# Linear attention and expert layer: scores by 32x64 tiles, exp ahead of the clamp, weight stream behind the first input

**Trace summary.** The page is one execution under the profiler, slowest core; times in us unless marked ns, Lnnn a source line. Parts: engine busy times, 40 slices in busy tenths (PEclk is TensorE's granted clock), DMA queues, the critical chain, the costliest instruction groups (busy, mean ns, idle before and its releaser), DMA issues.

```text
span 78.8 us, 2063 instructions; the slowest of 8 cores (78.0 to 78.8 us)
## 1 busy us (share of the span) xinstructions
PE 71.3 (90%) x669; PEld 66.7 (85%) x669; DVE 45.9 (58%) x115; ACT 35.8 (45%) x72; POOL 37.2 (47%) x54
## 2 busy tenths in 40 slices
PE   2999899989799996999999999999999999999900
PEld 1278887879699894999999999999999999999900
DVE  0006575136598988999996163647765555673170
ACT  4119774147798613960504415543345333218040
POOL 4991264979999970495054261466644300000000
PEclk9999999999999999999999999999999999999999
DMA  0833999999999999994000000000000000000002
GB/s 0 228 73 26 299 249 296 309 316 320 278 321 339 334 318 310 327 382 189 11 0 0 0 0 8 0 0 4 0 0 0 0 8 0 0 0 0 0 0 67
DMA packets 4041, 9.88 MB, mean 125 GB/s; under 512 B 448, under 2 KB 832, under 8 KB 4032
## 3 DMA queue, kind: packets, MB, share of 16 engines
q1 hardware_dynamic: 3888, 9.70, 39.7%
q10 hardware_dynamic: 144, 0.07, 0.3%
HBM read 9.64 MB, written 0.13 MB: 124 GB/s over the span
## 4 chain that ended last, share of the span: by engine, by line
PE 77%; DVE 9%; issue 6%; ACT 4%; DVEq 1%; ACTq 0%
PE bank L759 25%; PE bank L749 12%; PE bank L753 11%; PE bank L750 11%; PE bank L623 3%; PE bank L598 2%; PE bank L591 2%; PE bank L659 2%; PE bank L650 1%; PE bank L643 1%; PE bank L705 1%; PE bank L667 1%; DVE yo L575 1%; PE bank L603 1%; DVE choice L515 1%
## 5 line engine op out<-in xcount | busy, mean ns | idle before, releaser
L277 POOL TENSOR_TENSOR wl<-raw,wh 128x512 fp32r<-128x512 f32 x21 | 26.8, 1289 | 18.5 <-ACT wh L356 17.3
L362 ACT ACTIVATE sil<-bank 128x512 f32<-128x512 f32 x23 | 13.6, 597 | 26.2 <-PE bank L753 25.9
L749 PE MATMUL bank<-x1h,wh 128*128 128x256 f32 x84 | 25.2, 300 | 0.2 <-DVE hid L466 0.2
L753 PE MATMUL bank<-x1l,wh 128*128 128x256 f32 x84 | 23.7, 282 | 0.0
L750 PE MATMUL bank<-x1h,wl 128*128 128x256 f32 x84 | 23.6, 281 | 0.0
L759 PE MATMUL bank<-raw,hid 128*128 128x128 f32 x184 | 22.9, 275 | 0.0
L759 PEld LDWEIGHTS bank<-raw,hid 128*128 128x128 f32 x184 | 21.8, 191 | 0.0
L749 PEld LDWEIGHTS bank<-x1h,wh 128*128 128x128 f32 x84 | 15.9, 189 | 0.5 <-issue 0.4
L468 DVE TENSOR_TENSOR bank<-bank,sil 128x512 f32<-128x512 f32 x14 | 9.8, 698 | 10.7 <-ACT sil L362 10.7
L750 PEld LDWEIGHTS bank<-x1h,wl 128*128 128x128 f32 x84 | 15.9, 189 | 0.0
L753 PEld LDWEIGHTS bank<-x1l,wh 128*128 128x128 f32 x84 | 15.8, 188 | 0.0
(11 more groups left out here) (127 smaller groups left out, 73.0 us busy)
## 6 DMA issues: line engine op xcount, KB each, us to landing
raw<-w_units SPq DMA_DIRECT2D x23, 384.0 KB, 14.1
in_a<-a_in SPq DMA_DIRECT2D x1, 259.0 KB, 3.0
in_b<-b_in SPq DMA_DIRECT2D x1, 256.0 KB, 4.0
in_router<-router_in SPq DMA_DIRECT2D x1, 64.0 KB, 3.8
out<-yo SPq DMA_DIRECT2D x1, 64.0 KB, 1.6
out<-yo ACTq DMA_DIRECT2D x1, 64.0 KB, 1.6
```

The costliest lines, as they stand in the source:

```text
L277: G.tensor_tensor(wl[:, u % W_SLOTS, :], raw[:, u, 0:GU], wh[:, u % W_SLOTS, :].bitcast(f32), ALU.subtract).then_inc(s_wl, 1)
L362: S.activation(sil[:, u % SIL_SLOTS, :], gbank(u), ACT.Silu).then_inc(s_sil, 1)
L749: mm(own, big, x1h[:, :], start=True, stop=False, skip_group_check=True)
L753: last = mm(own, big, x1l[:, :], start=False, stop=True, skip_group_check=True)
```

**Timings so far.**

| | us |
|---|---|
| median of 3 runs (lowest to highest) | 80.56 (80.25 to 80.69) |
| the profiled execution's own time | 80.62 |
| its span on core 1, the slowest (all cores 78.0 to 78.8) | 78.8 |
| PE busy | 71.3 (90%) |
| DVE, ACT, POOL busy | 45.9, 35.8, 37.2 |

**Task.**

```python
# linear attention, 16 heads of 8, chunks of 32 tokens
q = (elu(q) + 1.0) * scale
k = elu(k) + 1.0
def step(carry, inp):
    attn = einsum('bhld,bhmd->bhlm', qi, ki) * causal
    num = einsum('bhlm,bhme->bhle', attn, vi) + einsum('bhld,bhde->bhle', qi, S)
    den = attn.sum(-1) + einsum('bhld,bhd->bhl', qi, Z)
    S = S + einsum('bhmd,bhme->bhde', ki, vi); Z = Z + ki.sum(axis=2)
out = (num / maximum(den, 1e-06)) @ W_out.T
x = layernorm(x + out)
# expert layer, 64 experts of width 88, two shared ones, 8 chosen per token
x = layernorm(x + sum_e rw[t, e] * down_e(silu(gate_e(x)) * up_e(x)) + shared(x))
```

**Patch.** Queries and keys each go through exp directly from PSUM; VectorE then clamps the result at one and takes the larger of it and the value plus one. Before, ScalarE took relu of the negative ahead of exp. The queries are now expanded by head (qx) in place of the keys. A score matmul has the 64 keys of a chunk as 64 output partitions, those of even chunks on the lower half and of odd chunks on the upper, and two heads' queries as 128 moving columns. A value product contracts 64 partitions, one head and one chunk at a time, into a PSUM tile for each chunk parity. The denominator's clamp and the scale move into the division. SyncE starts the weight stream when a_in has landed, not b_in. Constants move from GpSimd to VectorE, and some work changes its order behind the output projection. The column `low` (one on the lower 64 partitions) is added to a_in.

```diff
-            sp.wait_ge(s_in_b, 16)
+            sp.wait_ge(s_in_a, 16)
...
+            pool.wait_ge(s_fq, 1)
+            G.tensor_scalar(qx[:, 3, :], fq[:, :], in_a[:, A_HMASK + 3:A_HMASK + 4], None, ALU.mult)\
+                .then_inc(s_qxp, 1)
 
             def values(t):
 
-                for c in range(2):
-                    for n in range(2):
-                        dst = vx[HALF * n:HALF * n + HALF, 2 * t + c].rearrange("p g r (m d) -> p g (r m) d", d=HD)
-                        src = vt[HALF * c:HALF * c + HALF, t, 0:E].rearrange("p (g r m d) -> p g r m d", g=QUADS,
-                                                                            r=PAIRS, d=HD)
-                        if 4 * t + 2 * c + n:
-                            pool.wait_ge(s_vx, 4 * t + 2 * c + n)
-                        G.tensor_copy(dst[:, :, n:n + (HQ + 2) + 1:HQ + 2, :], src[:, :, :, n, :]).then_inc(s_vx, 1)
-
-            after("vx")
+                G.tensor_copy(vx[:, t].rearrange("p g m (k d) -> p g (m k) d", d=HD)[:, :, 0:HQ * HQ:HQ + 1, :],
+                              vt[:, t, 0:E].rearrange("p (g m d) -> p g m d", g=QUADS, d=HD)).then_inc(s_vx, 1)
+
+            pool.wait_ge(s_set, SET["vx"])
             pool.wait_ge(s_vt, 1)
             values(0)
             values(1)
...
+            act.wait_ge(s_q, 1)
+            S.activation(eq[:, :], qb, ACT.Exp).then_inc(s_eq, 1)
             act.wait_ge(s_k, 1)
-            S.activation(nk[:, :], kb, ACT.Relu, scale=-1.0).then_inc(s_nk, 1)
-            act.wait_ge(s_nk, 1)
-            S.activation(ek[:, :], nk[:, :], ACT.Exp, scale=-1.0).then_inc(s_ek, 1)
-            act.wait_ge(s_q, 1)
-            S.activation(nq[:, :], qb, ACT.Relu, scale=-1.0).then_inc(s_nq, 1)
-            act.wait_ge(s_nq, 1)
-            S.activation(eq[:, :], nq[:, :], ACT.Exp, scale=-1.0).then_inc(s_eq, 1)
+            S.activation(ek[:, :], kb, ACT.Exp).then_inc(s_ek, 1)
             act.wait_ge(s_prek, 1)
-            S.activation(npk[:, :, :].rearrange("p c k -> p (c k)"), prekb, ACT.Relu, scale=-1.0).then_inc(s_npk, 1)
-            act.wait_ge(s_fk, 1)
-            for h in range(PAIRS, HQ):
-                S.activation(kx[:, :, h, :], fk[:, :].rearrange("p (c k) -> p c k", k=HALF), ACT.Copy,
-                             scale=in_a[:, A_HMASK + h:A_HMASK + h + 1]).then_inc(s_kxb, 1)
-            act.wait_ge(s_npk, 1)
-            S.activation(epk[:, :, :], npk[:, :, :], ACT.Exp, scale=-1.0).then_inc(s_epk, 1)
+            S.activation(epk[:, :], prekb, ACT.Exp).then_inc(s_epk, 1)
+            act.wait_ge(s_fq, 1)
+            for m in (1, 2):
+                S.activation(qx[:, m, :], fq[:, :], ACT.Copy, scale=in_a[:, A_HMASK + m:A_HMASK + m + 1])\
+                    .then_inc(s_qxa, 1)
             act.wait_ge(s_val, 1)
             S.activation(vt[:, :, 0:E], valb.rearrange("p (c k) -> p c k", k=E), ACT.Copy).then_inc(s_vt, 1)
+
+            def allowed(t):
+                S.activation(att[:, 0:2, t].rearrange("p g m q -> p g (m q)"),
+                             bank[:, 4:6, 2 * P * t:2 * P * t + 2 * P], ACT.Relu).then_inc(s_att_a, 1)
+
+            act.wait_ge(s_score, 1)
+            allowed(0)
             act.wait_ge(s_kt, 1)
-            S.activation(kw[:, :, :].rearrange("p n k -> p (n k)"), kwb, ACT.Copy).then_inc(s_kw, 1)
-
-            def allowed(t, banks):
-                S.activation(att[:, banks, 2 * t:2 * t + 2].rearrange("p g c r k -> p g (c r k)"),
-                             bank[:, 4 + banks.start:4 + banks.stop, 2 * P * t:2 * P * t + 2 * P], ACT.Relu,
-                             scale=SCALE).then_inc(s_att_a, 1)
-
-            act.wait_ge(s_score, 1)
-            allowed(0, slice(0, 2))
-            allowed(1, slice(0, 2))
-            act.wait_ge(s_att_v, 1)
-            allowed(1, slice(2, 4))
-
-            for t in range(TILES):
-                own = slice(P * t, P * t + P)
-                act.wait_ge(s_dmax, t + 1)
-                S.activation(lnd[:, own], dmax[:, own], ACT.Ln).then_inc(s_lnd, 1)
-                act.wait_ge(s_lnd, t + 1)
-                S.activation(rd[:, own], lnd[:, own], ACT.Exp, scale=-1.0).then_inc(s_rd, 1)
+            S.activation(kw[:, 0:2, :].rearrange("p n k -> p (n k)"), kwb[:, 0:2 * P], ACT.Copy).then_inc(s_kw, 1)
+            S.activation(kw[:, 2:4, :].rearrange("p n k -> p (n k)"), kwb[:, P:3 * P], ACT.Copy, scale=low)\
+                .then_inc(s_kw, 1)
+            allowed(1)
+
+            act.wait_ge(s_den, 1)
+            S.activation(lnd[:, :], denb, ACT.Ln).then_inc(s_lnd, 1)
+            act.wait_ge(s_lnd, 1)
+            S.activation(rd[:, :], lnd[:, :], ACT.Exp, scale=-1.0).then_inc(s_rd, 1)
...
+            V.memset(ones[:, :], 1.0).then_inc(s_set, 1)
+            V.memset(vx[:, :, :, :, :], 0.0).then_inc(s_set, 1)
+            V.memset(mean[:, :], 1.0 / E).then_inc(s_set, 1)
+
+            def feature(f, m, b):
+                return V.scalar_tensor_tensor(f, b, 1.0, m, ALU.add, ALU.max)
+
+            def below_one(m, e):
+                return V.tensor_scalar(m, e, 1.0, None, ALU.min)
+
+            dve.wait_ge(s_eq, 1)
+            below_one(mq[:, :], eq[:, :]).then_inc(s_mq, 1)
+            dve.wait_ge(s_mq, 1)
+            feature(fq[:, :], mq[:, :], qb).then_inc(s_fq, 1)
             dve.wait_ge(s_ek, 1)
-            V.scalar_tensor_tensor(fk[:, :], kb, 0.0, ek[:, :], ALU.max, ALU.add).then_inc(s_fk, 1)
-            dve.wait_ge(s_in_a, 16)
+            below_one(mk[:, :], ek[:, :]).then_inc(s_mk, 1)
+            dve.wait_ge(s_mk, 1)
+            feature(fk[:, :], mk[:, :], kb).then_inc(s_fk, 1)
+            dve.wait_ge(s_fq, 1)
+            V.tensor_scalar(qx[:, 0, :], fq[:, :], in_a[:, A_HMASK:A_HMASK + 1], None, ALU.mult).then_inc(s_qxv, 1)
+            dve.wait_ge(s_epk, 1)
+            below_one(mpk[:, :], epk[:, :]).then_inc(s_mpk, 1)
+            dve.wait_ge(s_mpk, 1)
+            feature(pk[:, :, :].rearrange("p c k -> p (c k)"), mpk[:, :], prekb).then_inc(s_pk, 1)
             dve.wait_ge(s_fk, 1)
-            V.tensor_tensor(kx[:, :, 0:PAIRS, :],
-                            fk[:, :].rearrange("p (c k) -> p c k", k=HALF).unsqueeze(2)
-                            .to_broadcast([P, CHUNKS, PAIRS, HALF]),
-                            in_a[:, A_HMASK:A_HMASK + PAIRS].unsqueeze(1).unsqueeze(3)
-                            .to_broadcast([P, CHUNKS, PAIRS, HALF]), ALU.mult).then_inc(s_kxa, 1)
-            dve.wait_ge(s_eq, 1)
-            V.scalar_tensor_tensor(fq[:, :], qb, 0.0, eq[:, :], ALU.max, ALU.add).then_inc(s_fq, 1)
-            dve.wait_ge(s_made, MADE["ones"])
+            dve.wait_ge(s_set, SET["ones"])
             V.tensor_tensor_scan(cum[:, :], ones[:, :], fk[:, :], 0.0, ALU.mult, ALU.add).then_inc(s_scan, 1)
-            dve.wait_ge(s_epk, 1)
-            V.scalar_tensor_tensor(pk[:, :, :].rearrange("p c k -> p (c k)"), prekb, 0.0,
-                                   epk[:, :, :].rearrange("p c k -> p (c k)"), ALU.max, ALU.add).then_inc(s_pk, 1)
-            dve.wait_ge(s_score, 1)
-            V.tensor_scalar(att[:, 2:4, 0:2].rearrange("p g c r k -> p g (c r k)"), bank[:, 6:8, 0:2 * P], 0.0, SCALE,
-                            ALU.max, ALU.mult).then_inc(s_att_v, 1)
+
+            def allowed(t):
+                dve.wait_ge(s_score, 1)
+                V.tensor_scalar(att[:, 2:4, t].rearrange("p g m q -> p g (m q)"),
+                                bank[:, 6:8, 2 * P * t:2 * P * t + 2 * P], 0.0, None, ALU.max).then_inc(s_att_v, 1)
+
+            allowed(0)
             dve.wait_ge(s_st, 1)
             dve.wait_ge(s_scan, 1)
-            dve.wait_ge(s_fq, 1)
             V.scalar_tensor_tensor(prod[:, :], cum[:, :], st0[:, E:E + 1], fq[:, :], ALU.add, ALU.mult)\
                 .then_inc(s_prod, 1)
-            dve.wait_ge(s_made, MADE["bpre"])
-            V.tensor_tensor(sm0[:, :], st0[:, 0:E], bpre[:, :], ALU.mult).then_inc(s_sm0, 1)
+            dve.wait_ge(s_made, MADE["bown"])
+            V.scalar_tensor_tensor(sm0[:, :], st0[:, 0:E], seen, bown[:, :], ALU.mult, ALU.mult).then_inc(s_sm0, 1)
+            allowed(1)
             dve.wait_ge(s_states, 1)
             V.tensor_tensor(sma[:, :, :], partb.rearrange("p (n e) -> p n e", e=E),
                             bown[:, :].unsqueeze(1).to_broadcast([P, 3, E]), ALU.mult).then_inc(s_sma, 1)
-            dve.wait_ge(s_den, 1)
-            for t in range(TILES):
-                own = slice(P * t, P * t + P)
-                V.tensor_scalar(dmax[:, own], denb[:, own], 1e-6, None, ALU.max).then_inc(s_dmax, 1)
 
             def divide(t):
-                dve.wait_ge(s_num, t + 1)
-                dve.wait_ge(s_rd, t + 1)
-                V.tensor_tensor(aot[:, t, :], numt[t], rd[:, P * t:P * t + P], ALU.mult).then_inc(s_ao, 1)
+                dve.wait_ge(s_num, 1)
+                dve.wait_ge(s_rd, 1)
+                V.scalar_tensor_tensor(aot[:, t, :].rearrange("p (j q) -> p j q", q=HALF),
```

(208 more changed lines are left out.)

**After the run.** The kernel now needs 8.5% more time.

The changed kernel takes 87.4 us (86.94 to 88.0, 4 runs) against 80.62 us (80.25 to 80.89, 4 runs), a ratio of 1.085 (95% interval 1.076 to 1.094). It is slower by 6.8 us, and the forecast of 79.9 us (79.0 to 81.0) missed.

What follows compares the result with a forecast made beforehand. TensorE, full behind the first 22 us, was taken as the bound, so the end follows the router's logits. 0.1 + 0.6 - 0.55 - 0.4 - 0.3 + 0.3 + 0.5 + 0.3 = 0.55 us, 0.65 with GpSimd copies: 79.9 us, range 79.0 to 81.0.

Steps and rivals of the forecast that it cites:

- behind them TensorE is full, so the end moves by what the router's logits move: Behind the first 22 us TensorE has no slack; the kernel's end shifts as the logits' start, 20.46 us before.
- the sum of what moves the logits: Gains and losses ahead of the router's logits, 0.55 us gained, 0.65 us with fewer GpSimd copies.
- The doubling from 64 to 128 value-product instructions: Value products on half the rows: 1.7 us against 1.16, 0.55 us more.
- the weight stream is not what TensorE waits for: Weight stream issued at about 4.3 us, from 5.6 us: only feeds GpSimd earlier, which TensorE does not wait for.
- The rival that the prediction named: Small tiles overlap only four deep: scores 2.0 us, value products 2.3 us, end 81.1 us; slower had chance 0.18.
- Scores with 64 columns of weights and 128 moving columns: Still 64 score instructions, at 22 ns in place of 31 ns: 1.4 us, 0.6 us less.
- Value products in 128 instructions: At 18 ns 2.3 us, at the overlap of eight tiles some 1.5 us; taken as 1.7 us.
- The start of the scores: First score at 8.1 us against 8.18: one ScalarE pass of 0.38 us less, one VectorE pass more, keys second.
- The way to the last output projection: Head 0.1, scores 0.6 and GpSimd copies 0.1 us gained; value products 0.55 and denominator wait 0.4 us lost.
- The stretch from the last output projection to the logits: First output 0.3 us later; gains of 0.3 us (cleared banks, carried products), 0.5 us (second normalise), 0.3 us (variance).
- both halves divided after one signal: Division ahead of the output projection: one signal for both halves delays the first output by about 0.3 us.
- the earlier second normalise and the earlier variance: Before the logits: normalise no longer behind the 1.04 us subtraction, 0.5 us; variance ahead of second unit's products, 0.3 us.

**Why the prediction was wrong.**

**The main cause.** TensorE ran out of program. Its instructions are counted here with matmuls, weight loads and semaphore waits. In the changed kernel it reached the 443rd at 13.7 to 14.4 us, in the middle of the value products, while the 16 KB packet with the next instructions landed only at 14.6 to 17.1 us behind the weight stream; it went on 1.2 to 1.6 us after that landing on each of the eight cores. The pause is 3.1 us in the mean of the cores (1.7 to 4.3 us from the 443rd to the 444th instruction), and behind it the clock stands at half (1.2 of 2.4 GHz) for 3.4 us on core 0, 6.8 to 6.9 us on six cores and 10.3 us on core 5. Before the change TensorE came to that instruction at 17.7 to 18.6 us, and the packet had landed by 16.5 us. With three weight units sent early and the others held until the scores were done, and every matmul of the change kept, the packet landed at 10.9 to 12.4 us, no core paused, and the kernel took 82.0 and 82.6 us in place of 87.4 us. There the DMA engines were loaded again while the value products ran (on core 4 they were busy for all of that stretch), so small tiles beside a full load are not what stalls.

**What the pause and the clock are worth.** The start of the router's logits, as the mean of eight cores, was 20.2 us before, 20.8 us in that run without the pause, and 26.2 us in the changed kernel. Of the 6.0 us between the first and the last, 0.6 us are the new order's own, 3.1 us the pause, and 2.3 us remain for the half clock and what it delays; this last part is a difference, not a measurement. On core 5 from the output projection to the logits it took 7.1 us (21.11 to 28.22 us) with the clock at half, and 4.4 us (15.98 to 20.38 us) at full clock in the run without the pause. The clock goes with the pause: with it, in the changed kernel and with its stream's start put back, the clock fell to half at 16.6 to 19.4 us on all 16 cores; with the same matmuls and the stream held, it fell on none of 16 before 32 us. But the pause is not the only way to it. With half of the value products left out the clock fell at 17.1 to 17.7 us on three cores without any such pause, and with 64 tiny matmuls added to the old kernel on all eight, with TensorE busy. What sets it off there stays open.

**Where the reasoning failed.** The step "behind them TensorE is full, so the end moves by what the router's logits move" held: the mean span grew by 5.7 us, the logits' start by 6.0 us. What failed is the sum of what moves the logits. It counted each group of matmuls by its duration and each wait by its semaphore, and had no term for instructions as such. The doubling from 64 to 128 value-product instructions was priced at 0.55 us, for their durations. With their weight loads they are 128 instructions more, in a stage made shorter by faster scores, and TensorE came to its 443rd instruction 4.2 us sooner: at 13.5 to 14.4 us the kernel before was only at its 315th. The prediction also said that the weight stream is not what TensorE waits for. As data it isn't; but it fills the DMA engines that the program has to pass. The rival that the prediction named, small tiles that overlap too little and cost 1.2 us, was the wrong one: both groups of small tiles took less than forecast.

The Trainium skill, page "Runtime: NRT & Kernel Launch", section "Instruction fetch mechanics", has the engine's program refilled in blocks of 16 KiB, 256 instructions, by a DMA queue of the engine's own while the present block runs, at a cost that is mostly hidden. The trace agrees on the size (packets of 16,384 bytes on the queue marked "instruction"); on the cost it agrees for the kernel before and not for the changed one, which paused for 1.7 to 4.3 us.

**The early stream.** It is not the cause. With its start put back behind the second input, b_in, the changed kernel took 87.31 us, and the old kernel with the early start was 0.996 times itself.

**The terms that were sized by themselves.** Read from the runs without the pause:

- Scores with 64 columns of weights and 128 moving columns: forecast 1.4 us, measured 1.21 us, from 2.01 us. The direction was right and the gain larger, 0.8 us.
- Value products in 128 instructions: forecast 1.7 us, measured 1.62 us, from 1.3 us. An instruction on half the rows cost 13 ns, one on all rows 20 ns.
- The start of the scores: forecast 8.1 us, from 8.2 us, measured 8.5 us in the mean of the cores, from 8.3 us. The second step on VectorE and the keys behind the queries cost at least what the missing ScalarE pass gave; their shares were not measured apart.
- The way to the last output projection: the terms ahead of it add up to 0.15 us later, the GpSimd copies included, and it was measured 0.4 us later (16.70 from 16.28 us, mean of the cores).
- The stretch from the last output projection to the logits: forecast 0.8 us shorter, measured 0.2 us longer (4.1 us, from 3.9 us). Before the change the first output projection ran 1.7 us ahead of the last (14.57 and 16.28 us), so that the first half of the tokens was ready for the first weight unit 0.3 us behind the last. With both halves divided after one signal the first output projection came 1.8 us later, where the prediction had 0.3 us, and the first weight unit starts 0.8 us behind the last. From there TensorE works without a break to the logits, 3.3 us against 3.6 us before: that is all that the earlier second normalise and the earlier variance gave, where the prediction had 0.8 us. This term turned the forecast gain of the stage into a loss.

So the change would not have been a clear gain even without the pause: the logits' mean start was 0.6 us later, where the sum had them 0.65 us earlier, and that run took 1.017 times the kernel before (1.004 to 1.029).

**What to carry to other kernels.**

Count the instructions of an engine as well as their time: many short matmuls in a row use up the program that the engine holds, and the next block has to come through DMA engines that a saturated weight stream occupies (a 16 KB packet of program landed here 5.2 to 7.7 us after TensorE had 256 instructions left, and 1.8 to 2.7 us after with the stream held). When "issue" ends a wait in the middle of a group, at the same instruction on each core, look at the instruction queue's packets before looking at the operands. The test for it is to move the other DMA traffic and leave every matmul as it is: here the pause went with it. A pause is not the whole price: here 3.1 us of it brought 2.3 us more behind it, most of that time at half clock.

**What the runs showed of the hardware that was not expected.**

- The 16 KB packet of program took 4.4 to 6.7 us from TensorE's 187th instruction (256 ahead of the 443rd) to its landing under the full stream in the kernel before, 5.2 to 7.7 us in the changed kernel, and 1.8 to 2.6 us with the whole stream held back. That it is asked for at about the 187th is an inference from these times, not seen.
- After the landing it took another 1.24 to 1.55 us until the next instruction ran, on all 16 cores of the changed kernel and of the one with its weight stream put back behind b_in.
- The granted clock can fall to half with TensorE never idle: behind 64 tiny matmuls (32 outputs, 8 columns, zeros), which took 1.75 us, it stood at 0.50 from 12 to 14 us while TensorE was busy for 2.00 of 2.00 us. The old kernel took 1.044 times its time with them (84.58 us, some 3.6 us more), of which the tiny matmuls' own time is 1.75 us. The data's share in this, all zeros, was not tried.
- It fell too on three cores of the kernel without half of its value products, where TensorE had been idle for 0.6 us at most at a time since 10 us. The Trainium skill, page "TensorE: Matmul & The Clock Gate", section "HAM oscillation — how this bites in real kernels", tells of idle stretches of TensorE that bring the half clock; the changed kernel's pause, 1.5 to 4.1 us of idle TensorE, agrees in kind, with the clock at 0.50 behind it, and these two runs show the half clock without such a pause.

Left open: where exactly the next block is requested, and why the pause on core 7 (4.3 us) is two and a half times that of core 1 (1.7 us); their packets landed at 17.08 and 14.55 us, with the same stream ahead of them.
